# Half steps' remainders moved to GpSimd, and block 1's statistics, silus and unread products rearranged, in a fused recurrence and expert kernel

### Which function is being tuned?

```python
def _wkv(time_decay, time_first, k, v):          # per channel, over T steps
    w = -jnp.exp(time_decay); u = time_first
    def step(carry, kv_t):                       # aa, bb: decayed sums of exp(k)*v and exp(k)
        aa, bb, pp = carry; kt, vt = kv_t
        ww = u + kt; q = jnp.maximum(pp, ww)
        e1 = jnp.exp(pp - q); e2 = jnp.exp(ww - q)
        y_t = (e1 * aa + e2 * vt) / (e1 * bb + e2)
        ww2 = pp + w; q2 = jnp.maximum(ww2, kt)
        e1b = jnp.exp(ww2 - q2); e2b = jnp.exp(kt - q2)
        return ((e1b * aa + e2b * vt, e1b * bb + e2b, q2), y_t)
    ...

def _moe_forward(x, gate_w, w_gate, w_up, w_down):   # E = 16 experts, width 176, K = 6
    scores = jax.nn.softmax(h @ gate_w.T, axis=-1)
    topk_w, topk_idx = jax.lax.top_k(scores, K)
    cw = cw.at[jnp.arange(T)[:, None], topk_idx].add(topk_w)
    for e in range(E):
        out = jax.nn.silu(h @ w_gate[e].T) * (h @ w_up[e].T) @ w_down[e].T
        y = y + cw[:, e:e + 1] * out
    ...

x = x + tanh(g_xattn) * _wkv(time_decay, time_first, _layernorm(x), ctx_2048)   # x: 16 x 128 x 256
x = x + tanh(g_ffn) * _moe(_layernorm(x), gate_w, w_gate, w_up, w_down)
```

### What does the change do?

It has six parts. The remainders of all 20 half steps are computed by GpSimd from SBUF in place of VectorE from PSUM (`IN_PSUM` is empty), and the weighted activation is written to SBUF. Block 1's statistics stand at step 10 in place of 7, the parts behind them at most one step or two later; the weights' splits 9 to 15 stand one to three steps later and, on GpSimd, behind the inverse deviations. The silus ahead of block 1's exponentials are joined by one rounding, and one more silu stands ahead of the second unit's last step. The variance's epsilon is added by GpSimd. The unread products shrink from 16, 11 and 3 calls to 8, 6 and 2, with one more between the first unit's two transposes. The first unit's tokens are loaded by two transfers, and the second unit's moments are computed behind the first unit's normalisation. The routing difference stays in PSUM.

```diff
+IN_PSUM = range(0)
...
-SPLITS = {7: 2, 8: 4, 9: 5, 10: 7, 11: 9, 12: 11, 13: 13, 14: 18, 15: 20, 16: 23, 17: 25, 18: 26, 19: 27, 20: 28, 21: 29}
+SPLITS = {7: 2, 8: 4, 9: 6, 10: 8, 11: 10, 12: 12, 13: 16, 14: 19, 15: 21, 16: 23, 17: 25, 18: 26, 19: 27, 20: 28, 21: 29}
 SPLIT_AT = {n: j for j, n in SPLITS.items()}
 
 BESIDE = {
-    "load_k": (1, 0), "load_v": (3, 0), "k_statistics": (7, 1), "k_offsets": (8, 2), "k_normalise_0": (9, 2),
-    "k_normalise_1": (10, 2), "k_normalise_2": (11, 2), "k_normalise_3": (11, 2), "exps": (12, 4),
-    "turn_k": (13, 4), "new_sums_0": (14, 5), "new_sums_1": (15, 5), "load_x": (15, 6), "weigh_new_0": (15, 6),
-    "weigh_new_1": (16, 6), "denominator_0": (16, 7), "denominator_1": (17, 7), "weigh_0": (17, 7), "weigh_1": (18, 7),
-    "first_steps": (17, 7), "weighed_sums_0": (18, 8), "weighed_sums_1": (19, 8), "numerator": (20, 10),
-    "quotient_0": (21, 11), "x1_0": (22, 12), "x1_1": (23, 13), "turn_x1": (25, 14), "h_statistics": (26, 15),
-    "h_normalise": (27, 16), "turn_h": (28, 17), "logits": (29, 18), "route": (30, 19), "turn_cw": (31, 20),
+    "load_k": (1, 0), "load_v": (3, 0), "k_statistics": (10, 1), "k_offsets": (11, 2), "k_normalise_0": (11, 2),
+    "k_normalise_1": (11, 2), "k_normalise_2": (12, 2), "k_normalise_3": (12, 2), "exps": (13, 4), "turn_k": (14, 4),
+    "new_sums_0": (15, 5), "new_sums_1": (16, 5), "load_x": (15, 6), "weigh_new_0": (16, 6), "weigh_new_1": (17, 6),
+    "denominator_0": (17, 7), "denominator_1": (18, 7), "weigh_0": (18, 7), "weigh_1": (19, 7), "first_steps": (18, 7),
+    "weighed_sums_0": (19, 8), "weighed_sums_1": (20, 8), "numerator": (21, 10), "quotient_0": (22, 11),
+    "x1_0": (23, 12), "x1_1": (24, 13), "turn_x1": (25, 14), "h_statistics": (26, 15), "h_normalise": (27, 16),
+    "turn_h": (28, 17), "logits": (29, 18), "route": (30, 19), "turn_cw": (31, 20),
 }
 
-INVERT = ({17: (0,), 18: (1,), 19: (2,), 20: (3, 4), 21: (5, 6), 22: (7,)},
+INVERT = ({18: (0,), 19: (1,), 20: (2, 3), 21: (4, 5), 22: (6, 7)},
           {8: (0,), 9: (1, 2), 10: (3,), 11: (4, 5), 12: (6, 7)})
...
-        head_xk_in = [signal(f"head_xk_in{u}", (16,)) for u in range(2)]
+        first_xk_in = [signal(f"first_xk_in{i}", (16,)) for i in range(2)]
+        head_xk_in = signal("head_xk_in", (16,))
...
         def wait_a_lo(engine, n):
 
-            if n < HALVES:
-                engine.wait_ge(half_lo_ready.sem, n + 1)
+            if n in IN_PSUM:
+                engine.wait_ge(half_lo_ready.sem, n + 1 - LEAD)
             else:
-                engine.wait_ge(a_lo_ready.sem, n + 1 - HALVES)
+                engine.wait_ge(a_lo_ready.sem, n + 1 - len([i for i in IN_PSUM if i < n]))
...
+            def warm(n):
+
+                for i in range(n):
+                    nc.tensor.matmul(ps_gate[:, i % 2, 0:P], ident[:, :], ident[:, :], start=True, stop=True)
...
                     mm.then_inc(x1_turned.sem, 1)
+                    if (u, i) == (0, 0):
+                        warm(1)
...
-                if 2 <= n < HALVES + 2:
+                if n - 2 in IN_PSUM:
                     wait_a_lo(pe, n - 2)
                 elif n >= 2:
                     pe.wait_ge(act_ready.sem, n - 1)
...
             pe.wait_ge(ident_ready.sem, 1)
             turn_k(0)
             turn_k(1)
             pe.wait_ge(sum_a.sem, sum_a.at(0))
-            warm(16)
+            warm(8)
             turn_x1(0)
-            warm(11)
+            warm(6)
             turn_h(0)
-            warm(3)
+            warm(2)
...
             def silu(n):
                 w = WORK[n][3]
                 act.wait_ge(gate_done.sem, n + 1)
-                if 2 <= n < HALVES + 2:
+                if n - 2 in IN_PSUM:
                     act.wait_ge(act_ready.sem, n - 1)
                 elif n >= 2:
                     wait_a_lo(act, n - 2)
...
-                a = ps_up[:, n % 2, 0:w] if n < HALVES else a32[:, n % 2, 0:w]
+                a = ps_up[:, n % 2, 0:w] if n in IN_PSUM else a32[:, n % 2, 0:w]
...
-            for u in range(2):
-                n0, n1 = seq0(u), seq0(u) + runs_of(u)
-                act.dma_start(xk[:, n0:n1, :], x_tok[:, n0:n1, :]).then_inc(head_xk_in[u].sem, 16)
+            for i in range(runs_of(0)):
+                act.dma_start(xk[:, i, :], x_tok[:, i, :]).then_inc(first_xk_in[i].sem, 16)
+            n0, n1 = seq0(1), seq0(1) + runs_of(1)
+            act.dma_start(xk[:, n0:n1, :], x_tok[:, n0:n1, :]).then_inc(head_xk_in.sem, 16)
...
-                if n == LEAD - 2 or due("logits", n):
+                if n in (LEAD - 2, LEAD - 1) or due("logits", n):
                     silu(n + 1)
                     early_silu = n + 1
...
                     u = due("exps", n)
                     silu(n + 1)
+                    early_silu = n + 1
                     if n < ENDS[0]:
                         silu(n + 2)
-                    early_silu = n + 1 if n > ENDS[0] else n + 2
+                        round_a(n + 1)
+                        early_silu = early_a = n + 2
                     new_exps(u)
                     if n < ENDS[0]:
-                        round_a(n + 1)
+                        round_a(n + 2)
                     own_exps(u)
-                    if n < ENDS[0]:
-                        round_a(n + 2)
-                        early_a = n + 2
                 prepare(n)
...
-            def inverse_deviation(u, eps_done, rs_done):
+            def inverse_deviation(u, mv_done, eps_done, rs_done):
                 some = slice(seq0(u), seq0(u) + runs_of(u))
+                pool.wait_ge(mv_done.sem, mv_done.at(u))
+                nc.gpsimd.tensor_scalar(var_eps[:, some], mv[:, some, 1], EPS, None, ALU.add).then_inc(eps_done.sem, 1)
                 pool.wait_ge(eps_done.sem, eps_done.at(u))
                 nc.gpsimd.tensor_tensor(rs[:, some], var_eps[:, some], minus_half[:, some],
                                         ALU.pow).then_inc(rs_done.sem, 1)
...
             def tile(n):
                 w = WORK[n][3]
-                if n >= HALVES:
+                if n not in IN_PSUM:
                     pool.wait_ge(a_hi_ready.sem, n + 1)
                     nc.gpsimd.tensor_tensor(a_lo[:, n % 2, 0:w], a32[:, n % 2, 0:w], a_hi[:, n % 2, 0:w].bitcast(F32),
                                             ALU.subtract).then_inc(a_lo_ready.sem, 1)
-                if n in SPLIT_AT:
-                    split_w(SPLIT_AT[n])
...
+                if n in SPLIT_AT:
+                    split_w(SPLIT_AT[n])
...
-            def statistics(u, src, where, arrived, bn_done, mv_done, eps_done):
+            def first_sums(u, src, where, arrived, bn_done):
                 n0, n = seq0(u), runs_of(u)
                 for i in range(n):
                     if arrived is x1_turned:
                         dve.wait_ge(x1_turned.sem, x1_turned.at(u, bank_mates(u, i)))
+                    elif u == 0:
+                        dve.wait_ge(arrived[i].sem, 16)
                     else:
                         dve.wait_ge(arrived.sem, 16 if u < 2 else arrived.at(u))
                     last = nc.vector.bn_stats(bn[:, n0 + i, :], src[:, where(i), :])
                 last.then_inc(bn_done.sem, 1)
+
+            def moments(u, bn_done, mv_done):
+                n0, n = seq0(u), runs_of(u)
                 dve.wait_ge(bn_done.sem, bn_done.at(u))
                 nc.vector.memset(carrier[:, :], 0.0)
                 for i in range(n):
                     last = nc.vector.bn_aggr(mv[:, n0 + i, :], bn[:, n0 + i, :])
                 last.then_inc(mv_done.sem, 1)
-                dve.wait_ge(mv_done.sem, mv_done.at(u))
-                nc.vector.tensor_scalar(var_eps[:, n0:n0 + n], mv[:, n0:n0 + n, 1], EPS, None,
-                                        ALU.add).then_inc(eps_done.sem, 1)
+
+            def k_sums(u):
+                first_sums(u, xk, lambda i: seq0(u) + i, (first_xk_in, head_xk_in)[u] if u < 2 else xk_in, k_bn)
 
             def k_statistics(u):
-                statistics(u, xk, lambda i: seq0(u) + i, head_xk_in[u] if u < 2 else xk_in, k_bn, k_mv, k_eps)
+                k_sums(u)
+                moments(u, k_bn, k_mv)
 
             def h_statistics(u):
-                statistics(u, ps_tok, lambda i: lane(u, i), x1_turned, h_bn, h_mv, h_eps)
+                first_sums(u, ps_tok, lambda i: lane(u, i), x1_turned, h_bn)
+                moments(u, h_bn, h_mv)
...
-                nc.vector.tensor_tensor(cw[:, n0:n1, :], exps_of(u), rest[:, n0:n1, 0:EXPERTS],
+                nc.vector.tensor_tensor(exps_of(u), exps_of(u), rest[:, n0:n1, 0:EXPERTS],
                                         ALU.subtract).then_inc(cw_raw.sem, 1)
...
-                    last = nc.vector.tensor_scalar(cw[:, i, :], cw[:, i, :], rsum[:, i:i + 1], None, ALU.mult)
+                    last = nc.vector.tensor_scalar(cw[:, i, :], exps_of(u)[:, i - n0, :], rsum[:, i:i + 1], None, ALU.mult)
...
```

(30 more changed lines are left out.)

### Where does the old version spend its time?

How to read it: one execution, slowest core, us unless ns; L and a number is a source line. 1 busy time by engine, 2 the same in 40 slices (tenths; PEclk the granted TensorE clock), 3 DMA queues, 4 the chain that set the end, 5 groups by cost and what they waited for, 6 DMA issues and landing times.

```text
span 422.5 us, 5942 instructions
## 1 busy us (share of the span) xinstructions
PE 403.4 (95%) x2036; PEld 341.9 (81%) x2036; DVE 252.9 (60%) x517; ACT 180.4 (43%) x324; POOL 181.6 (43%) x137
## 2 busy tenths in 40 slices
PE   1989997999999999999999999999999999999996
PEld 1879887988888888888888888888888888888884
DVE  6889854998546346898536545997536433233332
ACT  5555367433466237332445237232445232322321
POOL 2784414746674325843322335743322332323322
PEclk9999999999999999999999999999999999999999
DMA  8435424423521442321211532321112321212121
GB/s 263 149 116 151 137 64 128 137 87 113 176 63 25 124 154 74 124 77 53 73 50 53 153 117 66 115 74 67 59 52 57 114 76 57 72 53 74 59 67 50
DMA packets 22301, 39.85 MB, mean 94 GB/s; under 512 B 3376, under 2 KB 6224, under 8 KB 22272
## 3 DMA queue, kind: packets, MB, share of 16 engines
q1 hardware_dynamic: 17104, 28.47, 21.4%
q10 hardware_dynamic: 5168, 11.01, 8.3%
HBM read 37.24 MB, written 2.23 MB: 93 GB/s over the span
## 4 chain that ended last, share of the span: by engine, by line
PE 88%; DVE 4%; issue 3%; ACT 2%; POOL 1%; DMA 1%; DVEq 0%; ACTq 0%; POOLq 0%
PE ps_up L380 10%; PE ps_gate L380 9%; PE ps_y L384 9%; PE ps_up L381 9%; PE ps_up L384 9%; PE ps_y L381 9%; PE ps_y L380 9%; PE ps_gate L381 9%; PE ps_gate L384 9%; PE ps_mix L433 1%; PE ps_mix L401 1%; PE ps_mix L449 1%; POOL w_lo L792 1%; PE ps_mix L414 1%; DMA xk<-x_tok 1%
## 5 line engine op out<-in xcount | busy, mean ns | idle before, releaser
L830 POOL TENSOR_TENSOR a_lo<-a,a_hi 128x512 fp32r<-128x512 f32 x78 | 107.2, 1375 | 194.2 <-ACT a_hi L722 194.2
L1067 DVE TENSOR_TENSOR ps_up<-a,ps_up 128x512 f32<-128x512 f32 (+1 forms) x92 | 59.9, 652 | 128.0 <-PE ps_up L384 99.0
L722 ACT CAST a_hi<-a 128x512 fp32r<-128x512 f32 x78 | 48.4, 621 | 158.7 <-DVE a L1070 158.7
L380 PE MATMUL ps_up<-h_hi,w_hi 128*128 128x512 f32 (+1 forms) x196 | 72.6, 374 | 3.6 <-DVE a_lo L1078 3.6
L380 PE MATMUL ps_gate<-h_hi,w_hi 128*128 128x512 f32 (+1 forms) x196 | 73.8, 380 | 0.0
L380 PE MATMUL ps_y<-a_hi,w_hi 128*128 128x512 f32 (+1 forms) x196 | 71.8, 370 | 0.0
L381 PE MATMUL ps_up<-h_hi,w_lo 128*128 128x512 f32 (+1 forms) x196 | 71.8, 370 | 0.0
L381 PE MATMUL ps_y<-a_hi,w_lo 128*128 128x512 f32 (+1 forms) x196 | 71.8, 370 | 0.0
L381 PE MATMUL ps_gate<-h_hi,w_lo 128*128 128x512 f32 (+1 forms) x196 | 71.7, 370 | 0.0
L708 ACT ACTIVATE a<-ps_gate 128x512 f32<-128x512 f32 (+1 forms) x98 | 54.3, 554 | 36.6 <-PE ps_gate L384 35.2
L1070 DVE TENSOR_TENSOR a<-ps_up,cw_b 128x512 f32<-128x512 f32 x78 | 53.9, 691 | 7.1 <-DMA cw_b<-cw_rows 4.5
(11 more groups left out here) (105 smaller groups left out, 417.6 us busy)
## 6 DMA issues: line engine op xcount, KB each, us to landing
cw_b<-cw_rows SPq DMA_DIRECT2D x29, 256.0 KB, 3.2
w_raw<-w_all ACTq DMA_DIRECT2D x12, 384.0 KB, 4.4
w_raw<-w_all SPq DMA_DIRECT2D x10, 384.0 KB, 3.6
cw_b<-cw_rows SPq DMA_DIRECT2D x14, 224.0 KB, 2.8
cw_b<-cw_rows SPq DMA_DIRECT2D x14, 192.0 KB, 2.7
cw_b<-cw_rows SPq DMA_DIRECT2D x14, 160.0 KB, 2.5
cw_b<-cw_rows SPq DMA_DIRECT2D x17, 128.0 KB, 2.9
out<-x_x SPq DMA_DIRECT2D x8, 256.0 KB, 4.4
```

The lines of the kernel that those rows point to most:

```text
L380: nc.tensor.matmul(dst, w[0], m_hi, start=start, stop=False)
L722: nc.scalar.copy(a_hi[:, n % 2, 0:w], a).then_inc(a_hi_ready.sem, 1)
L830: nc.gpsimd.tensor_tensor(a_lo[:, n % 2, 0:w], a32[:, n % 2, 0:w], a_hi[:, n % 2, 0:w].bitcast(F32), ALU.subtract).then_inc(a_lo_ready.sem, 1)
L1067: nc.vector.tensor_tensor(up, a, up, ALU.mult).then_inc(gu_ready.sem, 1)
```

### How fast was the old version?

| | |
|---|---|
| median of 3 runs | 425.45 us (424.81 to 425.53) |
| profiled execution, its own time | 424.29 us |
| its span | 422.5 us |
| mean granted TensorE clock | 0.992 |
| busy: TensorE, VectorE, ScalarE, GpSimd | 403.4, 252.9, 180.4, 181.6 us |
| idle time of TensorE that ended with a remainder of VectorE (`a_lo`, L1078) | 3.6 us in 4 waits, the longest 2.4 |
| remainder on GpSimd, 512 columns (L830) | 78 of 1375 ns |
| weights' remainder on GpSimd (L792) | 22 of 1904 ns |

### What was expected?

TensorE, busy without a gap from about 84 us, was taken as the bound; only its earlier waits could change. Sum: 425.45 - 1.2 (head) - 1.9 (steps 7 and 8) - 0 (exponentials) = 422.4 us, range 419.6 to 425.6.

### Faster or slower?

The edit hardly moved the run time (-0.44%).

| | before | changed |
|---|---|---|
| median | 425.25 us (424.81 to 425.53) | 423.17 us (422.74 to 423.75) |
| ratio, 95% interval | | 0.9956 [0.9947, 0.9966] |
| profiled execution, its own time | 424.29 | 423.75 |
| span, mean granted clock | 422.5, 0.992 | 421.9, 0.996 |
| busy: TensorE, VectorE, ScalarE, GpSimd | 403.4, 252.9, 180.4, 181.6 | 399.7, 246.6, 181.3, 197.6 |

The changed kernel is 2.1 us faster, 0.44%. So the traces tell where time is won and lost, and the medians how much.

The account below looks back on a forecast made before the run.

Parts of the forecast that it names:

- the move only as a load on GpSimd: Steps 16 to 19: GpSimd does the remainders beside four weighings and two weight remainders; estimated new wait 1 to 2 us.
- the head: Before the first gate product: fewer unread products, about 1.0 us less, and first sequence loaded alone, perhaps 0.2; counted 1.2.
- The step on the unread products: Head: with eight and one calls left in place of 16, the second transpose starts near 17.25 us, about 1.0 less.
- loading the first sequence alone gives 0.2 more: Head: loading the first sequence alone may give 0.2 us on top of the gain from fewer unread products.
- steps 7 and 8: Block 1's statistics and a VectorE remainder away: about 1.0 us less idle, 1.6 less if the clock stays up; weighed, 1.9.
- the exponentials: Block 1's exponentials: TensorE's 2.35 us idle falls to about 1.2, but a new GpSimd wait of 1 to 2; nothing gained.
- time can only change ahead of 84 us: From about 84 us on TensorE is busy without a gap, so only the head and block 0's half steps can change.

### Why was the prediction right in sum and wrong in its terms?

The forecast was 422.4 us and faster; measured were 423.17. The direction and the size stood, but two of its three terms were mis-sized, and a gain of 1.4 us and losses of 1.2 and 1.3 us were missing. That the sum came within 0.8 us is partly luck.

**The main cause.** The gain comes from taking the half steps' remainders (0.42 us each) off VectorE: with them back there the changed kernel took 424.71 us, ratio 0.9995 to before, so no gain. In that trace TensorE waits 2.96 us at block 1's exponentials for one such remainder, which stands behind a scan that takes 2.84 us beside GpSimd's weight remainder. The lead over the kernel before (by how much the first gate product of a step starts earlier) falls there from 6.49 us at step 16 to 0.20 at step 20; in the changed kernel it falls from 7.01 to 3.06. These are single traces. In the kernel before a half step's remainder was read from the PSUM buffer that a later up product writes, so that product had to wait for it; read from SBUF it holds back the down product alone. The prediction had the move only as a load on GpSimd.

The move by itself brings nothing either. Added alone to the kernel before it gave 424.68 us, no gain, as two collisions took what was won: the power that gives the second unit's inverse deviation stood behind a weight remainder on GpSimd (TensorE waited 2.5 us), and VectorE's scalings of the routing weights ran from SBUF beside a weight remainder (1.5 us). With the power first on GpSimd too the kernel took 425.11, as TensorE then waited 2.7 us for the routing weights; with the routing difference kept in PSUM besides, 422.65, ratio 0.9944 [0.9929, 0.9959], which is the whole gain of the change (0.9956). The prediction had the routing part in no term. So in the step numbers of before the move paid only with its partners; the routing part was tried only on top of the turned order. The changed kernel does not need the first: with the weight remainder ahead of the power again it took 422.23. And its moved weight splits leave no weight remainder beside the scalings (both take 0.38 us at 52.9 us, and the next weight remainder starts at 58.9), so whether it needs the routing part was not tried.

**What it said of the head: 1.2 us less.** Only 0.2 were won by the first gate product in these two traces (22.80 against 23.00 us). The step on the unread products held: the transposes had waited behind them and now start 0.17 us after x1 (the tokens with the recurrence's result added) is written, where 1.2 us had passed. In three of the four traces with the head of before the transposes start 1.2 to 1.5 us after x1; in the fourth it is 0.24. The step that failed is that loading the first sequence alone gives 0.2 more. The second unit's tokens, now third in the queue, let VectorE start on them at 5.84 in place of 4.94 us; the first unit's scans stand behind their normalisation and start at 9.19 in place of 8.38, and x1 is 0.8 us later. Turning VectorE's order so that the first unit is normalised 0.8 us earlier moved the first gate product by 0.02 us. The six traces with the changed head and VectorE's order as changed bear this out: VectorE starts on the second unit's tokens at 5.17 to 5.84 us, and the first gate product follows 16.9 to 17.0 us later in each. One pair of traces does not measure the head, though. In the four traces with the head of before the first gate product starts at 22.05 to 23.35 us, as the 32 unread products take 5.2 to 6.5 us; in the seven with the changed head it starts at 22.10 to 22.80.

**What it said of steps 7 and 8: 1.9 us.** This term was right in size for its stretch: idle time and the clock fall at 51.4 us went, and the lead grows from 0.90 us at step 8 to 2.87 at step 10. But the statistics' place is not the one thing that gives it. With the statistics at step 7 again and the remainders on GpSimd the lead grows there from 0.98 to 2.96; with the statistics moved and the remainders on VectorE, from 0.94 to 3.17. Either part takes VectorE's remainder out from behind the statistics. With all step numbers of before the kernel took 421.72 (ratio 0.9932 to before), no slower than with them moved: the moved numbers win 1.7 us by step 11, by a missing wait for the routing weights, and lose more than that from step 17 on. The prediction left out two things nearby: a gain of 1.4 us between steps 0 and 5, where TensorE had waited 0.55 us for a remainder of VectorE (0.6 of it is there with the remainders on VectorE too), and a loss of 1.2 us at step 8, a wait of 1.0 us behind GpSimd's new remainders that is absent with them on VectorE.

**What it said of the exponentials: an idle 1.2 us, a new wait of 1 to 2 us for GpSimd, in sum nothing.** Both waits came, as 1.46 and 1.7 us, and the mechanism (weighings and a weight remainder ahead of the remainder of step 17) was as described: with that weight remainder three steps earlier the wait fell to 0.2 us. The term was mis-sized: the lead falls from 4.25 us at step 14 to 3.06 at step 20, and the clock fall behind the wait takes 1.2 more. So it was a loss of 2.4 us in this trace, not zero. The fall is not always paid: in four of the six executions of the changed kernel the mean clock was 0.999 or 1.00 and the time 422.7 to 423.2, in the other two 0.996 and 423.47 and 423.75. Nor is it paid in full: with the roundings placed as before, one trace had the same 1.7 us of waiting and no fall, 1.7 us more lead at step 21, and only 0.6 more at the end, as later waits took the rest. The rounding placed ahead of the exponentials gains nothing: with it back the kernel took 423.13.

**What it did not say.** Epsilon and power ahead of the weight remainder on GpSimd delay the weights of step 28, and 1.3 us of lead are lost. With the weight remainder first this wait is gone from the trace; the kernel took 422.23 us, ratio 0.9941 against 0.9956, with overlapping intervals. So the prediction's sentence that time can only change ahead of 84 us, where TensorE has no gap any more, was wrong: it holds for gains, but a reordered engine can open a gap later.

**Sum.** In the trace the head, the half steps up to 14 and the losses behind them give 0.20 + 4.05 - 2.4 - 1.3, the lead of 0.55 us that is left. The medians differ by 2.1 us, since the two traces are a quick execution of before (1.0 us under its median) and the slowest of the changed kernel (0.6 us over). For the changed kernel the clock fall accounts for that. For the kernel before it does not: its executions at a mean clock of 0.995 took 425.2 to 425.6 us and those at 0.992 took 424.0 to 425.3. The head is a candidate, as its length differs by 1.3 us between traces; how the rest divides over the stretches stays open.

### What carries over to other kernels?

An operation moved to an idle engine pays only if what stands behind it in that engine's queue, and what the other engine does at the same time in the same memory, are looked at with it: here three parts added in turn to the kernel before gave nothing, nothing and 2.5 us, the whole gain together. When the order of an off-path engine is changed, look for every later place where that order holds, not only the one it was changed for; and count a wait at its length plus the clock fall that may follow it. A change in several parts should be undone one part at a time: here, by the ratios, the moved step numbers cost 1.0 us and the order on GpSimd 0.6, the second within the noise, inside a change that was faster as a whole. And a wait that is mended shows in the end only as far as the next queue lets it.

### What did the runs show of the hardware?

Tiny VectorE operations from SBUF took as long as a large GpSimd one that ran beside them. In the changed kernel's timeline an operation on 128 x 4 elements takes 1.80 us and ends with GpSimd's weight remainder:

```profile
58.86 1.85 POOL L797 TENSOR_TENSOR w_lo<-w_raw,w_hi 128x768 fp32r<-128x768 f32 x1
...
58.93 1.80 DVE L915 SCALAR_TENSOR_TENSOR minus_mrs<-mv,rs 128x4 f32<-128x4 f32 x1 [0.71 <-POOL rs L805]
```

The same operation took 0.15 us in the kernel before, where no operation of GpSimd stood beside it. The two scalings of 128 x 16 took 1.96 us from SBUF and 0.38 us from PSUM, each time with a weight remainder of GpSimd that began 0.1 us after the first of them; from SBUF the longer of the two took 1.81 us, from PSUM 0.24. A scan of 128 x 512 that started 0.04 us after a weight remainder took 2.84 us in place of 1.21. The Trainium skill, page "SBUF — State Buffer", section "Who interferes with whom", says that VectorE and GpSimd share a port pair as an exclusive lock, taken by VectorE in a two-port mode or, against a GpSimd instruction that reads SBUF, for two SBUF inputs, and that the second to ask is blocked for a whole instruction. The trace agrees: the 128 x 4 operation has two SBUF inputs, as GpSimd's has, started 0.07 us after GpSimd's, and was held to its end.

On GpSimd the cost of few elements is not small: the power on 128 x 2 takes 0.71 us and on 128 x 4 1.04, the added epsilon 0.23, against 0.72 for a remainder of 128 x 256.
